# Vision tower in fp32: values projected one tile a turn into the output projection's bank, transposes behind the mix, and reordered router turns

## What was changed

In the window phases the values of one tile are projected each turn, behind the transposes, into the upper columns of the output projection's bank ps_r, and VectorE copies each tile by itself; the transposes follow directly behind the mix; keys 2 go to ps_x. ScalarE evicts the transposes and does the exponentials ahead of the evictions of queries and keys. In the router the store of the route moves ahead of the stores of z and zn, the projection ahead of the layer h1, and the last layer waits only for the first of the seven route steps of the group before.

```diff
 # window phase, SyncE
-                    j = part_of(i, L_V)
+                    j = part_of(i, L_V + 1)
                     if j is not None and j + XRING < PARTS:
-                        wait(sp, v_mm, j + 1)
+                        wait(sp, v_mm, 2 * (j + 1))
 # window phase, TensorE
-                def mix(i, n):
+                def mix(n):
...
-                    wait(pe, qk2_ready, 2 * min(i // 2, PARTS))
...
                 def project_qk01(j):
                     wait(pe, x_loaded[j % XRING], 16 * (j // XRING + 1))
-                    wait(pe, qk01_ready, 4 * j)
-                    wait(pe, v_ready, j - 1)
+                    wait(pe, qk2_ready, 2 * j)
...
-                def project_qk2(i, j):
-                    wait(pe, o_ready, min(i - L_PV + 1, NT))
-                    wait(pe, qk2_ready, 2 * j)
-                    packed_layer(pe, ps_o[:, PART:2 * PART], high, low, x[:, j % XRING, :, :], span(2, P)).then_inc(qk2_mm, 1)
-
-                def project_values(i, j):
-                    wait(pe, qk01_ready, 4 * min((i + 1) // 2, PARTS))
-                    for t in range(2):
-                        last = packed_rows(pe, ps_x[:, span(t, DIM)], x[:, j % XRING, :, :], span(t, P), high, low,
-                                           slice(2 * DIM, 3 * DIM))
-                    last.then_inc(v_mm, 1)
+                def project_qk2(j):
+                    wait(pe, qk01_ready, 4 * (j + 1))
+                    packed_layer(pe, ps_x[:, 0:PART], high, low, x[:, j % XRING, :, :], span(2, P)).then_inc(qk2_mm, 1)
+
+                def project_values(i, n):
+                    j, t = divmod(n, 2)
+                    wait(pe, v_ready, n)
+                    wait(pe, out_ready, min(i - L_PV, NT))
+                    packed_rows(pe, ps_r[:, DIM:2 * DIM], x[:, j % XRING, :, :], span(t, P), high, low,
+                                slice(2 * DIM, 3 * DIM)).then_inc(v_mm, 1)
...
                 def project(n):
                     wait(pe, o_ready, n + 1)
                     wait(pe, out_ready, n)
+                    wait(pe, v_ready, min(n + L_PV - L_V + 1, NT))
...
                     if tile(i, L_PV) is not None:
-                        mix(i, tile(i, L_PV))
+                        mix(tile(i, L_PV))
+                    if tile(i, L_T) is not None:
+                        transposes(tile(i, L_T))
+                    if tile(i, L_V) is not None:
+                        project_values(i, tile(i, L_V))
                     if part_of(i, 0) is not None:
                         project_qk01(part_of(i, 0))
-                    if part_of(i, L_V) is not None:
-                        project_values(i, part_of(i, L_V))
-                    if tile(i, L_T) is not None:
-                        transposes(tile(i, L_T))
                     if part_of(i, 1) is not None:
-                        project_qk2(i, part_of(i, 1))
+                        project_qk2(part_of(i, 1))
 # ScalarE, order of a turn: mix's eviction, queries and keys 0 and 1, transposes, keys 2, exponentials
 #                        -> mix's eviction, transposes, exponentials, queries and keys 0 and 1, keys 2
 # VectorE, behind the subtraction of the row maximum
-                    j = part_of(i, L_V)
-                    if j is not None:
-                        wait(dve, v_mm, j + 1)
+                    n = tile(i, L_V)
+                    if n is not None:
+                        j, t = divmod(n, 2)
+                        wait(dve, v_mm, n + 1)
                         wait(dve, v_placed, 4 * (j - 1))
-                        dve.tensor_copy(v[:, j % 2, :], ps_x[:, 0:2 * DIM]).then_inc(v_ready, 1)
+                        dve.tensor_copy(v[:, j % 2, t, :], ps_r[:, DIM:2 * DIM]).then_inc(v_ready, 1)
 # router, SyncE: store of the route ("if active(5)") from behind the stores of z and zn to behind that of h4
 # router, TensorE: the projection ("if active(1)") from behind h1's layer ("if active(4)") to ahead of it
-                        wait(pe, route_step, RS * (i - 4))
+                        wait(pe, route_step, RS * (i - 5) + 1 if not (isinstance(i, int) and i < 5) else 0)
```

More of the change, by code:

```diff
@@ L570, in window_phase @@
         k = mem.sb("k", [HALF, 2, 2, PART])
-        v = mem.sb("v", [P, 2, 2 * DIM])
+        v = mem.sb("v", [P, 2, 2, DIM])
         kmask = mem.sb("kmask", [HALF, 2, 2, 2, PART])
@@ L674, in mix @@
                     wait(pe, o_ready, n)
-                    wait(pe, qk2_ready, 2 * min(i // 2, PARTS))
+                    if kind == "tok" and n == 0:
+                        wait(pe, rows_set, 2)
                     for c in range(2):
@@ L718, in project @@
                         if kind == "tok":
-                            wait(pe, rows_set, 2)
                             wait(pe, rows_placed, 16)
@@ L728, in fold_columns @@
                     for at, name, norm, c0, rows in jobs:
-                        last = layer(pe, ps_r[0:rows, PART + at:PART + at + 1],
+                        last = layer(pe, ps_o[0:rows, PART + at:PART + at + 1],
                                      [w[name + "_raw"][0:feature_rows(c), c, c0:c0 + rows] for c in range(2)],
@@ L732, in fold_columns @@
                     last.then_inc(cols_mm, 1)
-                    layer(pe, ps_r[0:1, 0:DIM], [w["tok_v_b"][:, c:c + 1] for c in range(2)],
+                    layer(pe, ps_o[0:1, 0:DIM], [w["tok_v_b"][:, c:c + 1] for c in range(2)],
                           [w["tok_proj"][0:HALF, c, :] for c in range(2)]).then_inc(rows_mm, 1)
@@ L738, in fold_row @@
                     pe.wait_ge(rows_set, 1)
-                    layer(pe, ps_r[0:1, 0:DIM], [w["ffn_shift"][0:HALF, V_COL + c:V_COL + c + 1] for c in range(2)],
+                    layer(pe, ps_o[0:1, 0:DIM], [w["ffn_shift"][0:HALF, V_COL + c:V_COL + c + 1] for c in range(2)],
                           [w["ffn_proj"][0:HALF, c, :] for c in range(2)]).then_inc(rows_mm, 1)
@@ L772, in _ @@
                                        ACT.Copy).then_inc(o_ready, 1)
+                    n = tile(i, L_T)
+                    if n is not None:
+                        wait(act, mixed, n - 1)
+                        for c in range(2):
+                            wait(act, turned, 2 * n + c + 1)
+                            act.activation(probsT[:, n % 2, c, :, :].rearrange("p b q -> p (b q)"), ps_t[c][:, 0:PAIRS * P],
+                                           ACT.Copy).then_inc(pt_ready, 1)
+                    n = tile(i, L_S)
+                    if n is not None:
+                        wait(act, shift_done, n + 1)
+                        wait(act, turned, 2 * (n - 2))
+                        act.activation(probs[:, n % 3, :, :, :], shifted[:, n % 2, :, :, :], ACT.Exp,
+                                       scale=score_scale).then_inc(exped, 1)
                     j = part_of(i, 0)
@@ L782, in _ @@
                                            bias=qk_bias[HALF:P, c:c + 1]).then_inc(qk01_ready, 1)
[L783 to L789, removed]
                     j = part_of(i, 1)
@@ L792, in _ @@
                         wait(act, qk2_mm, j + 1)
-                        act.activation(k[:, j % 2, 1, :], ps_o[0:HALF, PART:2 * PART], ACT.Identity,
+                        act.activation(k[:, j % 2, 1, :], ps_x[0:HALF, 0:PART], ACT.Identity,
                                        bias=qk_bias[0:HALF, 2:3]).then_inc(qk2_ready, 1)
-                        act.activation(k[span(2, 2 * HD), j % 2, 0, :], ps_o[HALF:P, PART:2 * PART], ACT.Identity,
+                        act.activation(k[span(2, 2 * HD), j % 2, 0, :], ps_x[HALF:P, 0:PART], ACT.Identity,
                                        bias=qk_bias[HALF:P, 2:3]).then_inc(qk2_ready, 1)
[L797 to L802, removed]
             @block.gpsimd
@@ L818, in _ @@
                     if j is not None:
-                        wait(pool, v_ready, j + 1)
+                        wait(pool, v_ready, 2 * (j + 1))
                         wait(pool, mixed, 2 * (j - 1))
@@ L825, in _ @@
                                 wait(pool, v_placed, 4 * j + done)
-                            source = v[span(a, SEQ), j % 2, :].rearrange("p (t b h d) -> p t b h d", t=2, h=2, d=HD)
+                            source = v[span(a, SEQ), j % 2, :, :].rearrange("p t (b h d) -> p t b h d", h=2, d=HD)
                             pool.tensor_copy(vblk[span(hh, SEQ), j % 2, :, a, :, span(hh, HD)],
@@ L840, in fold_row_bias @@
                     dve.wait_ge(rows_mm, n + 1)
-                    dve.tensor_tensor(proj_rows[:, n, :], ps_r[0:1, 0:DIM], w[name][:, :], ALU.add).then_inc(rows_set, 1)
+                    dve.tensor_tensor(proj_rows[:, n, :], ps_o[0:1, 0:DIM], w[name][:, :], ALU.add).then_inc(rows_set, 1)
                 def fold_biases():
@@ L845, in fold_biases @@
                     for rows, cols in ((P, slice(0, V_COL)), (HALF, slice(V_COL, BIAS_COLS))):
```

(15 more changed lines are left out.)

## The program it belongs to

```python
# window attention, twice ("tok": L0_tok_ref, "ffn": L0_ffn_ref), 12 heads of 16
q, k, v = split(y @ qkv_w + qkv_b)
a = softmax(einsum('bwqhd,bwkhd->bwhqk', q, k) * dh ** -0.5)
o = einsum('bwhqk,bwkhd->bwqhd', a, v).reshape(B, N, D) @ proj_w + proj_b
x = x + o                                # "ffn": x + bits[:, :, 0:1] * o
# router (L0_ffn_ref)
e = gelu(layernorm(x) @ r_in_w.T + r_in_b)
g = mean(e[:, 1:, :], axis=1, keepdims=True)
h1 = gelu(concatenate([e, broadcast_to(g, e.shape)], -1) @ r_o1_w.T + r_o1_b)
h2 = gelu(h1 @ r_o2_w.T + r_o2_b)
bits = hard argmax(h2 @ r_o3_w.T + r_o3_b)
```

## Baseline

| what | us |
|---|---|
| median of three executions | 1241.45 |
| the profiled execution, its own time | 1243.75 |
| span of its trace | 1242.0 |
| PE busy (90%) | 1114.3 |
| DVE busy (57%) | 704.1 |
| ACT busy (48%) | 592.5 |
| POOL busy (33%) | 407.4 |
| "tok" output projections, first to last start | 266.0 to 404.4 |
| "ffn" output projections, first to last start | 899.0 to 1037.3 |
| router's projections, first to last start | 768.2 to 837.8 |

### Profiler output for the unedited kernel

How to read it: one execution, slowest core, us unless ns; L and a number is a source line. 1 busy time by engine, 2 the same in 40 slices (tenths; PEclk the granted TensorE clock), 3 DMA queues, 4 the chain that set the end, 5 groups by cost and what they waited for, 6 DMA issues and landing times. The chain is left out here.

```text
span 1242.0 us, 27867 instructions
## 1 busy us (share of the span) xinstructions
PE 1114.3 (90%) x10028; PEld 925.3 (75%) x10028; DVE 704.1 (57%) x1650; ACT 592.5 (48%) x1121; POOL 407.4 (33%) x581
## 2 busy tenths in 40 slices
PE   6999999788888899977999997897788887999997
PEld 6999998777776799964555555663677776899997
DVE  3332342067776364444989896684477884454542
ACT  0333324167775344423666665663477773333231
POOL 2132111156666111122445443210466662011010
PEclk8999999699999899987999998798699999999999
DMA  9823312112321111111111111563223312132131
GB/s 246 224 90 126 115 63 77 39 53 89 92 78 46 45 40 49 51 39 24 30 38 35 28 32 46 178 201 95 78 79 92 92 54 65 53 90 66 52 79 40
DMA packets 107895, 96.57 MB, mean 78 GB/s; under 512 B 21014, under 2 KB 101465, under 8 KB 106778
## 3 DMA queue, kind: packets, MB, share of 16 engines
q1 hardware_dynamic: 101402, 89.02, 25.0%
q10 hardware_dynamic: 6400, 6.29, 1.5%
HBM read 54.26 MB, written 34.73 MB: 72 GB/s over the span
## 5 line engine op out<-in xcount | busy, mean ns | idle before, releaser
L1193 POOL TENSOR_TENSOR cos_probs<-cos_probs,cos_rtotal 128x384 f32<-128x384 f32 x64 | 53.2, 832 | 80.5 <-DVE cos_rtotal L1233 79.8
L212 PE MATMUL patch_ps_patch<-front_patch_w,patch_raw 128*128 128x192 f32 x384 | 66.7, 332 | 11.0 <-DMA patch_raw<-in_patches 10.7
L212 PEld LDWEIGHTS patch_ps_patch<-front_patch_w,patch_raw 128*128 128x128 f32 x384 | 63.4, 193 | 12.0 <-DMA patch_raw<-in_patches 8.3
L212 PE MATMUL last_ps_f<-weights_fc,last_hT 128*128 128x192 f32 x384 | 67.0, 328 | 0.8 <-ACT last_hT L1877 0.8
L1379 ACT ACTIVATE mlp_hT<-mlp_ps_h,weights_ff_b 128x512 f32<-128x512 f32 x48 | 33.1, 689 | 67.5 <-PE mlp_ps_h L245 67.5
L212 PEld LDWEIGHTS last_ps_f<-weights_fc,last_hT 128*128 128x128 f32 x384 | 62.2, 190 | 2.6 <-ACT last_hT L1877 1.7
L212 PE MATMUL mlp_ps_f<-weights_ff,mlp_hT 128*128 128x192 f32 x384 | 63.9, 327 | 0.0
L429 PE MATMUL patch_ps_y<-weights_ff,patch_hT 128*128 128x192 f32 x384 | 63.7, 326 | 0.0
L429 PEld LDWEIGHTS patch_ps_y<-weights_ff,patch_hT 128*128 128x128 f32 x384 | 62.8, 190 | 0.7
L543 DVE SCALAR_TENSOR_TENSOR patch_yT<-patch_ps_h,front_ff_col,patch_yT 128x512 fp32r<-128x512 f32 x8 | 6.0, 751 | 100.6 <-ACT patch_yT L465 100.6
L212 PEld LDWEIGHTS mlp_ps_f<-weights_ff,mlp_hT 128*128 128x128 f32 x384 | 62.2, 190 | 0.3 <-ACT mlp_hT L1379 0.2
(11 more groups left out here) (283 smaller groups left out, 3085.8 us busy)
## 6 DMA issues: line engine op xcount, KB each, us to landing
patch_raw<-in_patches SPq DMA_DIRECT2D x8, 1536.0 KB, 7.5
scratch_y<-patch_yT ACTq DMA_DIRECT2D x16, 384.0 KB, 3.2
weights_part_xs<-scratch_y SPq DMA_DIRECT2D x16, 384.0 KB, 3.1
scratch_zn<-router_znT SPq DMA_DIRECT2D x16, 384.0 KB, 3.1
weights_part_xs<-scratch_zn SPq DMA_DIRECT2D x16, 384.0 KB, 3.1
ffn_res<-scratch_zb SPq DMA_DIRECT2D x16, 200.0 KB, 2.7
scratch_x<-patch_x SPq DMA_DIRECT2D x8, 384.0 KB, 2.9
tok_res<-scratch_x SPq DMA_DIRECT2D x16, 192.0 KB, 2.7
```

Of the source, the lines that this page charges most:

```text
L212: last = pe.matmul(out, a, b, start=(n == 0), stop=(n == len(lhs) - 1))
L1193: pool.tensor_tensor(probs[:, ring, :, :], probs[:, ring, :, :], rtotal[:, ring % 2, :].unsqueeze(2).to_broadcast([P, HH, SEQ]), ALU.mult) ...
```

## A guess before measuring

The prediction took a window-phase loop of 4.67 us a turn, 9.34 a pair against 9.39, to bound the gain, with TensorE waiting for GpSimd. It summed 1241 - 2 x 2 - 5 to about 1232 us, range 1212 to 1246.

## Measured

Slower: a run takes 1.3% more time than it did.

The changed kernel took 1258.55 us (median of four executions, 1254.26 to 1261.11) against 1243.16 us for the kernel before (median of four): the ratio is 1.0126 with a 95% interval of 1.0093 to 1.0159. It is slower by 1.3%, outside the range that was forecast. The profiled execution took 1257.31 us, its span is 1255.5 us.

The account below looks back on a forecast made before the run.

Parts of the forecast that it names:

- The step that failed: Router: VectorE's 11.9 us of waits for the route's store mostly go; less than half, 5 us, counted as time won.
- the loop in the window phases: Window phases: transposes, values, copy, sums, reciprocal, weights close into 4.67 us a turn, 9.34 a pair; gain 1 to 3 us a phase.
- the 1.07 us hole before every second mix: Window phases, TensorE: transposes' eviction stood behind four others on ScalarE; the hole would move to before the transposes.
- The rival named for the slower side: Window phases: loop handovers longer, 0.3 us more a turn over 60 turns, giving 1254 us; chance of slower 0.09.
- The time for the faster side: Window phases: loop shorter than its terms, 1 us a pair won, about 1208 us; chance of faster by over 1% 0.39.

## Review

### Why the prediction was wrong

The forecast was 1232 us (1212 to 1246), from 2 us won in each window phase and 5 us in the router. Measured were 1258.55 us against 1243.16.

**The main cause: the router's projection was moved ahead of h1's layer on TensorE, while ScalarE kept h1's gelu ahead of the copy of oT.** ScalarE works in order, so the copy, e's gelu and everything behind them on VectorE now waited for h1's layers and gelu, which stood behind the projection; VectorE's addition for the next group, on which the second half of the next projection waits, closed the loop. A middle turn of the router (one turn takes in one group of 512 tokens) went from 9.0 to 9.2 us, with one of 11.3 that had waited for the route, to 13.6 us. With the projection put back alone, the changed kernel took 1234.26 us, 24.3 us less, and its turns 9.0 to 9.1 us. With the projection left ahead, but ScalarE's copy put ahead of the gelu, it took 1241.10 us, so 17.5 of the 24.3 us hang on ScalarE's order. The 4.6 us more a turn are, from the rows: 1.8 for h1's layers at the full clock (813.10 to 814.89 in the kernel before), 0.7 for the gelu, and 2.2 because projection and layers ran at 1.2 GHz (2.93 less 1.57 for half the projection, 815.21 to 817.84 less 1.8 for h1), which sums to 4.7. The Trainium skill, "Trainium Architecture — The Big Picture", What this means for kernel authors, says that the engines are independent, and that work on one does not block work on another unless a semaphore is put between them; the trace agrees: ScalarE sat idle for 6.31 us until h1's layers were done, and the copy, which needs nothing of h1, stood behind that wait in ScalarE's own order.

**The step that failed** is the router's: "VectorE waits 11.9 us in total for the route's store; issued earlier, and with the last layer no longer waiting for the whole route, most of these waits go", counted as 5 us won. It priced two of the router's three edits and put the third, the move of the projection, at nothing without a reason; it never asked what stood behind the moved projection, on TensorE or on ScalarE. That third edit cost 24.3 us. The two edits that it priced were worth 8.2 us together (1242.43 us with the window part alone and the router as before, 1234.26 us with these two edits added). The wait for the store fell from 11.9 to 1.4 us, and TensorE's waits for the route, 5.6 us in the kernel before, went too; so that half was right in its direction and too small in its size. Which of the two edits won how much stays open.

**Held: the loop in the window phases.** The prediction said that the 1.07 us hole before every second mix would go and come back before the transposes, as transposes, values, copy, sums, reciprocal, weights and the next transposes close into a loop of 4.67 us a turn. Measured were 4.57 us (9.13 a pair of turns, against 9.39 before), the hole stood before the transposes with GpSimd's weights as its releaser, and the phases from first to last output projection won 1.7 and 1.2 us. That weights and reciprocal set the pace was shown in the kernel with the window part alone: with GpSimd's multiplication over half of the exponentials, 0.64 us less in the loop, the pair fell to 8.35 us, TensorE's own work, and the kernel by 28 us. A second reciprocal on VectorE, by which the one that counts ended 0.08 us later, lengthened the pair by 0.17 us, although VectorE had 1.7 us a pair to spare. That the values and their copy belong to the loop is read from the trace alone. The run that was to open the loop there, with the transposes put back behind the values, took 1247.41 us with a pair of 9.50 us: TensorE no longer waited for GpSimd, but for ScalarE's evictions of keys.

**Missed: the filling of the first window phase**, from the first query projection to the first output projection, 5.4 us longer (35.5 to 40.9 us; 39.4 with the window part alone, and 38.1 in the kernel with ScalarE's copy ahead). Keys 2 now share the bank ps_x and wait 2.04 us for ScalarE's evictions of the first part, the first transposes wait 2.16 us for GpSimd, and then the granted clock is 0.51 from 265 to 272 us, where the kernel before had 0.93 from 262 to 272. These are readings of traces; no run isolated them. The window part as a whole is worth nothing that can be measured: 1242.43 us, a ratio of 0.9986 (0.9963 to 1.0008), when it was run alone, where 4 us were forecast.

**The rival named for the slower side** was a longer loop in the window phases. The kernel did come out slower and near the time given with it (1254 us), but not for that reason: the loop was shorter than forecast, and the nearness of the number is chance. The time for the faster side, 1208 us, is 2 us above what its terms give (1241 less 30 less 5), which changes nothing here.

### What to carry to other kernels

When an instruction moves in one engine's order, look up the matching instruction in the order of every engine that consumes its result; a consumer left in its old place can make the work behind it wait for something it does not need, as the copy did here. Then follow each moved piece once round, from itself to itself a turn later: where such a loop is longer than any engine's own work, its sum is the turn, and a step on an engine with time to spare (GpSimd, busy 6.26 of 9.13 us) can be the one worth halving. Price every edit of a change by itself, above all those that come along as minor reorderings: here the window part was worth nothing measurable, the two small router edits together 8 us less, and the place of the projection 24 us more.

### What the runs showed of the hardware

Two reciprocals of 128x12 on VectorE with no wait between them started 0.14 us apart, though one is recorded with 0.23 us; the second was recorded with 0.17. The Trainium skill, "VectorE: DVE Perf Modes", The DRAIN you can't avoid, says that an instruction that is not held starts earlier; the trace agrees with 0.14 us.

In the router of the changed kernel TensorE's clock fell to its lower level without any long pause: from 811 to 818 us it was granted 0.51 while it was busy 5.78 of 7.00 us, its longest hole there 1.22 us. The fall came as that hole began (0.96 from 809.7 to 811.3, 0.50 from 811.3 to 812.5), behind transposes, a hole of 0.68 us, the four-column matmuls of the last layer and half a projection. The same came back in the next turns, at 825.0 to 831.5 with 0.50. In the window phases of the kernel before, a hole of 1.07 us in a pair of turns (300.45 to 309.84) left the clock at 1.00.
